# Two window-attention blocks on one TensorE queue: a longer lag between scores and transposes, turned rows behind the first scores, another order of the last outputs, fewer fillers

## The chip, the cores and the metric

The program runs on the 8 cores of one Trainium2 chip. Each core computes one of eight images and needs nothing of the others. The time is that of the slowest core, in microseconds (us). A core has TensorE (matmuls and transposes, writing to PSUM), VectorE, ScalarE, GpSimd and SyncE, which here issues most of the transfers. Each engine works through its own queue in order; they wait for one another by counters (semaphores).

## The reference, cut to what matters

Four layers follow one another on x of shape (8, 16, 16, 192), all in float32. The first and the last are window attention with a projection and an MLP; the second is a small gated bottleneck; the third mixes Fourier modes. The change touches the first and the last:

```python
xn = _layernorm(x, ln1_g, ln1_b)
# padded to 28 x 28, cut into four windows of 14 x 14
qkv = xw.reshape(Bw, N, C) @ qkv_w + qkv_b           # N = 196, 12 heads of 16
attn = q * HEAD_DIM ** (-0.5) @ k.transpose(0, 2, 1)
rel_h = jnp.einsum('bhwc,hkc->bhwk', r_q, Rh)
rel_w = jnp.einsum('bhwc,wkc->bhwk', r_q, Rw)
attn = attn.reshape(-1, WS, WS, WS, WS) + rel_h[..., :, None] + rel_w[..., None, :]
attn = jax.nn.softmax(attn.reshape(-1, N, N), axis=-1)
out = (attn @ v) ... @ proj_w + proj_b
x1 = shortcut + xu
return x1 + gelu(_layernorm(x1) @ mlp_w1 + mlp_b1) @ mlp_w2 + mlp_b2
```

## The kernel before, in words

An image has 16 x 16 tokens, so of the four windows one is full of real tokens and three are borders with 28, 28 and 4 real tokens. Attention is done in 8 pairs of 2 units each, 16 units (`PAIRS`). Six pairs hold the full window, one unit a head: pair 0 is heads of parity 0 in slot 0, pair 1 parity 1 in slot 0, pairs 2 and 3 the two parities in slot 2, pair 5 and pair 7 those in slot 1. Pairs 4 and 6 hold the borders and the corner of all heads.

The path of a unit runs over three engines. TensorE makes the scores of a pair (`scores`, L514 for full windows, L531 and L520 for borders) into one of four PSUM banks a unit. VectorE takes the maxima (`maxima_dve`, L739). ScalarE takes the exponentials with their sums (`exponentials_act`, L895, two instructions a unit and a read of the sum after each). TensorE transposes the result (`transposes`, L550, four a unit) into one of two PSUM banks, one for even and one for odd units. ScalarE saves the even units, VectorE the odd ones (`save_pt`, L363). Then TensorE multiplies by the values. Border units are divided by their sums before the transposes, half by VectorE and half by GpSimd (L744); the sums of full units are inverted (L759), widened by GpSimd (L766), turned by TensorE (`turn_inverse`, L566), copied by ScalarE (`copy_inverse_act`, L785) and multiplied into the outputs by VectorE (`save_outputs_dve`, L792).

The outputs come in three quads of four heads: quad 0 from pairs 0 and 1, quad 1 from pairs 2 and 3, quad 2 from pairs 5 and 7 (`outputs_full`, L575), each with its borders (`outputs_border`, L590), and the corners of all (`outputs_corner`, L602). The projection (L610) adds the quads for two tiles of 128 tokens. Its sum is added to the residual by VectorE (L837), which begins the second norm.

Ahead of the pairs lies the front (`front_pe`, `front_dve`, `front_act`): norm, transposes of the tokens (L253), saves (L259 by ScalarE, L264 by VectorE), query and key products (L440), relative position products (L453), value products (L462), and two sets of turned relative rows, one for each parity (`turned`, L489, 8 matmuls each). VectorE adds the turned rows to the masked queries, one place of parity and slot at a time in the order `Q_ORDER` (`queries_dve`, L701). Scores of a full pair need their place. Values of the border windows are made on TensorE (`border_values_pe`, L475) and saved by ScalarE (`border_values_act`, L886).

The order on every engine is written out by hand. `attention_pe` goes through the pairs: scores of pair p, then the transposes of pair p-1, with outputs in between; scores wait until the exponentials of pair p-2 have freed their banks. `keep_warm` issues matmuls whose result is not used, on zeros (L190); each is two records in the trace, as is each float32 matmul. Two such groups stand at the start: 16 ahead of the first transposes and 3 behind them. In the first block VectorE also clears `rel_tok[1]` (L723), once, ahead of the save of the norm.

## Time and profile before

| | |
|---|---|
| median of 3 runs | 143.05 us (142.82 to 143.16) |
| profiled execution | 142.34 us |
| span of its slowest core, core 4 | 140.6 us |
| spans of all cores | 138.2 to 140.6 us |
| busy: TensorE, ScalarE, VectorE, GpSimd | 126.7, 75.7, 66.1, 39.6 us |
| chain that ended last | TensorE 69%, ScalarE 15%, VectorE 9%, issue 4% |
| of it, fillers (L190) and exponentials (L895) | 11% and 10% |
| mean granted TensorE clock by core | 0.951 to 0.975 |

The span runs from the first to the last instruction of a core; a little time lies outside it. TensorE's busy time holds 24.0 us of fillers. The granted clock is a share of full speed. A row of the timeline gives start, duration, engine, line, operation, tiles with shapes, and in brackets how long the engine stood idle before and what released it. With a count (x8) a row covers that many instructions, and its duration is their busy time together. A row of a stretch gives its start and end, its length, the busy time (and count) of TensorE's matmuls, TensorE's weight loads, VectorE, ScalarE and GpSimd, the mean granted clock, the share of the DMA engines and GB/s.

### The profile page before, as it was taken

The page shows a single profiled execution, that of the slowest core. Times are in us where ns is not written, and L with a number is a line of the kernel's source. Part 1 is how long each engine was busy: PE and PEld are TensorE (multiplying, and loading weights), DVE is VectorE, ACT ScalarE, POOL GpSimd, SP SyncE. Part 2 cuts the span into 40 slices and gives each one's busy share as a digit, 9 for nine tenths or more (in the row PEclk, how much of TensorE's full clock was granted, in tenths as well). Part 3 has the DMA queues.
Part 4 walks back from the last instruction along what each step waited for, and adds up shares of the span by engine and source line. Part 5 has one row for each costly group of instructions (what it writes and reads, how often), then busy time and mean ns, then how long its engine had stood idle before and what let it go on. Part 6 is the DMA issues. An engine that isn't in the chain of part 4 may idle for free.

```text
span 140.6 us, 3465 instructions; the slowest of 8 cores (138.2 to 140.6 us)
## 1 busy us (share of the span) xinstructions
PE 126.7 (90%) x1368; PEld 104.2 (74%) x1368; DVE 66.1 (47%) x172; ACT 75.7 (54%) x235; POOL 39.6 (28%) x95
## 2 busy tenths in 40 slices
PE   7999997897769989998999999999798959997993
PEld 7988983664559668997778998895465648786992
DVE  5823259666862280034302570518768683264002
ACT  4166619979764228351527028635997775515520
POOL 8970261105221039306900002600113251003000
PEclk9999999999985799999999999999999995599999
DMA  4656890000099400169200000000000000000001
GB/s 97 176 112 113 198 201 24 2 5 0 12 196 232 110 4 5 36 126 232 83 0 5 0 0 0 5 0 0 2 5 0 5 0 5 2 0 5 0 0 56
DMA packets 5860, 7.21 MB, mean 51 GB/s; under 512 B 658, under 2 KB 4498, under 8 KB 5844
## 3 DMA queue, kind: packets, MB, share of 16 engines
q1 hardware_dynamic: 5700, 6.89, 21.8%
q8 instruction: 11, 0.18, 0.5%
q10 hardware_dynamic: 144, 0.10, 0.2%
q14 instruction: 5, 0.04, 0.1%
HBM read 6.79 MB, written 0.20 MB: 50 GB/s over the span
## 4 chain that ended last, share of the span: by engine, by line
PE 69%; ACT 15%; DVE 9%; issue 4%; POOL 1%; POOLq 0%; ACTq 0%
PE ps L190 11%; ACT probs L895 10%; PE ps L669 8%; PE ps L550 7%; PE ps L440 5%; PE ps L662 5%; PE ps L489 5%; PE ps L575 4%; PE ps L610 4%; ACT probsT L363 3%; DVE neg_max L739 2%; PE ps L453 2%; PE ps L462 2%; PE ps L531 2%; DVE x_n L247 2%
## 5 line engine op out<-in xcount | busy, mean ns | idle before, releaser
L895 ACT ACTIVATE probs<-ps,neg_max 112x196 f32<-112x196 f32 (+1 forms) x64 | 26.7, 434 | 10.8 <-DVE neg_max L739 10.6
L190 PE MATMUL ps<-idle_operand 128*128 128x128 f32 x166 | 24.0, 300 | 1.0 <-DVE idle_operand L1217 1.0
L550 PE MATMUL ps<-constants_and_vectors,probs 112*98 112x112 f32 (+1 forms) x128 | 20.0, 293 | 4.6 <-ACT probsT L363 2.1
L190 PEld LDWEIGHTS ps<-idle_operand 128*128 128x128 f32 x166 | 22.6, 214 | 1.7 <-DVE idle_operand L1217 1.0
L550 PEld LDWEIGHTS ps<-constants_and_vectors,probs 112*98 112x98 f32 (+1 forms) x128 | 13.6, 138 | 11.0 <-ACT probs L895 6.3
L739 DVE TENSOR_REDUCE neg_max<-ps 112x2 f32<-112x392 f32 (+1 forms) x32 | 16.8, 557 | 3.5 <-PE ps L531 2.1
L363 DVE COPY probsT<-ps 98x448 f32<-98x448 f32 (+1 forms) x16 | 10.2, 637 | 8.0 <-PE ps L550 8.0
L895 ACT ACTIVATION_READ_ACCUMULATOR probs<-ps,neg_max 112x1 f32 (+1 forms) x64 | 13.6, 213 | 0.0
L200 ACT ACT_TABLE_LOAD x9 | 11.5, 1283 | 1.3 <-PEq L1295 1.1
L669 PE MATMUL ps<-xnT,L_w 96*128 96x256 f32 x48 | 11.8, 382 | 0.0
L363 ACT COPY probsT<-ps 98x448 f32<-98x448 f32 (+1 forms) x16 | 8.8, 548 | 3.7 <-PE ps L550 3.7
L514 PE MATMUL ps<-k_pair,q_pair 64*112 64x196 f32 x96 | 10.7, 347 | 0.0
L848 DVE TENSOR_TENSOR x_res<-x_res,ps 128x192 f32<-128x192 f32 x4 | 1.4, 349 | 17.9 <-PE ps L662 17.9
L919 ACT ACTIVATE hT<-ps,constants_and_vectors 128x256 f32<-128x256 f32 x12 | 5.7, 471 | 7.4 <-PE ps L669 7.4
L669 PEld LDWEIGHTS ps<-xnT,L_w 96*128 96x128 f32 x48 | 8.8, 190 | 1.2 <-ACT xnT L259 0.3
L228 ACT ACTIVATE L_ln_std<-L_ln_moments,epsilon 128x1 f32<-128x1 f32 x8 | 2.4, 295 | 12.9 <-DVE L_ln_moments L223 12.9
L662 PE MATMUL ps<-L_w,hT 128*128 128x192 f32 x48 | 9.1, 326 | 0.0
L701 DVE SCALAR_TENSOR_TENSOR q_pair<-ps,constants_and_vectors,q_pair 128x256 f32<-128x256 f32 x12 | 5.4, 477 | 7.7 <-PE ps L489 7.7
L744 POOL TENSOR_SCALAR probs<-probs,border_inv 128x196 f32<-128x196 f32 x8 | 6.7, 840 | 8.0 <-DVE border_inv L749 7.6
L259 ACT ACTIVATE xnT<-ps,constants_and_vectors 96x256 f32<-96x256 f32 x5 | 2.8, 561 | 11.3 <-PE ps L253 11.3
L766 POOL COPY inverse_by_head_columns<-inv 112x128 f32<-112x128 f32 x12 | 3.2, 302 | 19.1 <-DVE inv L759 19.1
L662 PEld LDWEIGHTS ps<-L_w,hT 128*128 128x128 f32 x48 | 8.3, 190 | 0.4
(112 smaller groups left out, 205.9 us busy)
## 6 DMA issues: line engine op xcount, KB each, us to landing
L_w<-in_L_conv_mlp_w SPq DMA_DIRECT2D x4, 576.0 KB, 8.4
L_w_qkv<-in_L_qkv SPq DMA_DIRECT2D x2, 528.0 KB
k_pair<-in_key_onehot SPq DMA_DIRECT2D x6, 98.0 KB, 2.6
L_w_proj<-in_L_proj SPq DMA_DIRECT2D x2, 288.0 KB, 5.4
L_rel_pos<-in_L_rel_pos SPq DMA_DIRECT2D x16, 24.5 KB, 2.3
vectors_along_channels<-in_along SPq DMA_DIRECT2D x1, 384.0 KB, 4.8
dft<-in_dft SPq DMA_DIRECT2D x1, 288.0 KB, 5.2
idft<-in_idft SPq DMA_DIRECT2D x1, 288.0 KB, 6.3
```

Of the source, the lines that this page charges most:

```text
L190: nc.tensor.matmul(ps[:, bank, 0:128], idle[:, :], idle[:, :], start=True, stop=True)
L200: nc.scalar.activation(unused[:, n:n + 1], epsilon[:, 0:1], function)
L363: copy(probsT[:, u, 0:cols], PT[u][:, 0:cols]).then_inc(pt_saved[by_vector(u)], 1)
L440: mm = nc.tensor.matmul(ps[:, banks[part], 0:TOK], w_qkv[0:CH + 1 - k, k, at + 128 * part:at + 128 * part + 128], xnT[0:CH + 1 - k, k, :], ...
L489: mm = nc.tensor.matmul(dst, rel_tok[m][:, b, par, :, :].rearrange("p e k -> p (e k)"), ident, start=m == 0 and b == 0, stop=m == 1 and b ...
L514: mm = nc.tensor.matmul(S[bank][0:QHALF, t, :], q_pair[rows, par, slot, QHALF * t:QHALF * t + QHALF], k_pair[rows, slot, 0, :], start=True ...
L550: mm = nc.tensor.transpose(PT[u][:, at:at + q], probs[0:q, u % RING, t, HALF * k:HALF * k + HALF], start[0:q, 0:q])
L662: return nc.tensor.matmul(ps[:, Y_BANKS[t], 0:C], hT[:, f, 128 * t:128 * t + 128], w2[:, f, :], start=f == 0, stop=f == FT - 1)
L669: mm = nc.tensor.matmul(ps[:, H_BANKS[f % 3], 0:TOK], w1[:, k, 128 * f:128 * f + 128], xnT[0:CH, k, :], start=k == 0, stop=k == 1)
L739: nc.vector.tensor_reduce(neg_max[0:rows, u % RING, :], S[s_bank(u)][0:rows, :, :], AXX, ALU.max, negate=True).then_inc(max_done, 1)
L744: op(probs[:, u % RING, t, :], probs[:, u % RING, t, :], border_inv[:, u % RING, t:t + 1], None, ALU.mult).then_inc(border_ready[t], 1)
L895: ex = nc.scalar.activation(probs[0:rows, u % RING, t, :], S[s_bank(u)][0:rows, t, :], ACT.Exp, bias=neg_max[0:rows, u % RING, t:t + 1], a ...
```

## The change

It reorders four engines' queues and removes some fillers; no computation is added or dropped.

- `Q_ORDER` puts the place (parity 0, slot 1) second and (parity 1, slot 0) third.
- The second set of turned rows leaves the front and stands behind the scores of pair 0. VectorE's second query addition follows: pair 0's maxima, three queries, pair 1's maxima, two queries.
- From pair 2 on, the transposes on TensorE are those of pair p-2 behind the scores of pair p. Border outputs of quads 0 and 1 are split by the transposes of units 12 and 13; the full outputs of quad 2 stand ahead of the last turn of the inverse and of the first projection products.
- ScalarE saves unit u-3 behind the exponentials of each odd unit u, and the border values go behind unit 3. VectorE saves unit 2p-3 in pair p and normalises border units ahead of the maxima of the pair after.
- In the first block 11 fillers instead of 16 and 2 instead of 3; VectorE clears `rel_tok[1]` behind the save of the norm.

```diff
-Q_ORDER = [(0, 0), (1, 0), (0, 1), (0, 2), (1, 2), (1, 1)]
+Q_ORDER = [(0, 0), (0, 1), (1, 0), (0, 2), (1, 2), (1, 1)]
...
-                keep_warm(3, REL_BANKS[1])
+                keep_warm(2 if first else 3, REL_BANKS[1])
...
                 turned(pe, 0)
-                turned(pe, 1)
...
                 if u == 1:
-                    pe.wait_ge(q_ready, Q_ORDER.index((0, 2)) + 1)
+                    pe.wait_ge(q_ready, max(Q_ORDER.index((0, slot)) for slot in range(3)) + 1)
...
             def attention_pe(pe):
                 scores(pe, 0)
+                turned(pe, 1)
                 scores(pe, 1)
                 border_values_pe(pe)
-                for pair in range(1, len(PAIRS)):
-                    if pair > 1:
-                        scores(pe, pair)
-                    if pair == 3:
-                        pe.wait_ge(v_saved, 4)
-                    if pair == 5:
-                        outputs_full(pe, 1)
-                    if pair == 7:
-                        for quad in range(2):
-                            pe.wait_ge(inv_copied, quad + 1)
-                            outputs_border(pe, quad).then_inc(pv_done, 1)
-                    transposes(pe, 2 * pair - 2)
-                    transposes(pe, 2 * pair - 1)
-                    if pair == 3:
-                        outputs_full(pe, 0)
-                    if pair in (4, 6):
-                        turn_inverse(pe, pair // 2 - 2)
-                transposes(pe, UNITS - 2)
+                scores(pe, 2)
+                pair_transposes(pe, 0)
+                scores(pe, 3)
+                pair_transposes(pe, 1)
+                scores(pe, 4)
+                pair_transposes(pe, 2)
+                pe.wait_ge(v_saved, 4)
+                outputs_full(pe, 0)
+                scores(pe, 5)
+                pair_transposes(pe, 3)
+                turn_inverse(pe, 0)
+                scores(pe, 6)
+                pair_transposes(pe, 4)
+                pe.wait_ge(q_ready, len(Q_ORDER))
+                outputs_full(pe, 1)
+                turn_inverse(pe, 1)
+                scores(pe, 7)
+                pair_transposes(pe, 5)
+                pe.wait_ge(inv_copied, 1)
+                outputs_border(pe, 0).then_inc(pv_done, 1)
+                transposes(pe, 12)
+                pe.wait_ge(inv_copied, 2)
+                outputs_border(pe, 1).then_inc(pv_done, 1)
+                transposes(pe, 13)
+                pair_transposes(pe, 7)
                 outputs_corner(pe).then_inc(corner_done, 1)
                 pe.wait_ge(o_saved, 1)
                 outputs_border(pe, 2)
-                transposes(pe, UNITS - 1)
+                outputs_full(pe, 2).then_inc(pv_done, 1)
                 turn_inverse(pe, 2)
                 pe.wait_ge(proj_loaded, 16 * len(proj_loads))
                 for quad in range(2):
                     pe.wait_ge(o_saved, quad + 1)
                     projection(pe, 0, [quad])
-                outputs_full(pe, 2).then_inc(pv_done, 1)
...
                 if first:
                     for tile in (xnT, x_win):
                         nc.vector.memset(tile[CH:CH + 1, 0, :], 1.0).then_inc(ones_set, 1)
-                    nc.vector.memset(rel_tok[1][:, :, :, :, :], 0.0).then_inc(rel_zeroed[1], 1)
                 dve.wait_ge(start_loaded, 16)
                 N1.save_dve(dve)
+                if first:
+                    nc.vector.memset(rel_tok[1][:, :, :, :, :], 0.0).then_inc(rel_zeroed[1], 1)
...
                 queries_dve(dve, 0)
-                queries_dve(dve, 1)
...
             def attention_dve(dve):
-                for pair in range(len(PAIRS)):
+                maxima_dve(dve, 0)
+                maxima_dve(dve, 1)
+                for n in range(1, 4):
+                    queries_dve(dve, n)
+                maxima_dve(dve, 2)
+                maxima_dve(dve, 3)
+                for n in range(4, 6):
+                    queries_dve(dve, n)
+                for pair in range(2, len(PAIRS)):
+                    borders = 2 * pair - 2 in BORDERS
+                    if pair == 5:
+                        invert_dve(dve, 1)
+                    if borders:
+                        normalise_border_dve(dve, 2 * pair - 2)
                     maxima_dve(dve, 2 * pair)
-                    if 2 * pair - 1 in BORDERS:
+                    if borders:
                         normalise_border_dve(dve, 2 * pair - 1)
                     maxima_dve(dve, 2 * pair + 1)
-                    for n in (2 * pair + 2, 2 * pair + 3):
-                        if n < len(Q_ORDER):
-                            queries_dve(dve, n)
-                    if pair and pair < 7:
-                        save_pt(nc.vector.tensor_copy, dve, 2 * pair - 1)
-                    if pair in (2, 4):
-                        invert_dve(dve, pair // 2 - 1)
-                    if 2 * pair in BORDERS:
-                        normalise_border_dve(dve, 2 * pair)
+                    save_pt(nc.vector.tensor_copy, dve, 2 * pair - 3)
+                    if pair == 3:
+                        invert_dve(dve, 0)
                 save_outputs_dve(dve, 0)
-                save_outputs_dve(dve, 1)
                 save_pt(nc.vector.tensor_copy, dve, UNITS - 3)
                 invert_dve(dve, 2)
+                save_outputs_dve(dve, 1)
+                save_pt(nc.vector.tensor_copy, dve, UNITS - 1)
...
                 for u in range(UNITS):
                     exponentials_act(act, u)
-                    if u == 1:
+                    if u == 3:
                         border_values_act(act)
-                    if u == 10:
+                    if u >= 3 and u % 2:
+                        save_pt(nc.scalar.copy, act, u - 3)
+                    if u == 11:
                         copy_inverse_act(act, 0)
-                    if u == 14:
+                    if u == 13:
                         copy_inverse_act(act, 1)
-                    if u >= 2 and not by_vector(u - 2):
-                        save_pt(nc.scalar.copy, act, u - 2)
...
-                keep_warm(16, 5)
+                keep_warm(11, 5)
```

## Rows read from the trace of the kernel before

**Rows 1.** Cores: span and mean granted TensorE clock of two of them.

```profile
core 4: 140.6 us, clock 0.951
core 7: 139.2 us, clock 0.974
```

**Rows 2.** Stretches: busy time by engine, granted clock; core 4 (two), then core 0.

```profile
40.80:44.20 3.40, 3.07 (x90) 2.64 (x90) 1.26 (x4) 1.64 (x6) 0.53 (x2) 0.50 0.90 229
44.20:47.60 3.40, 3.40 (x24) 2.10 (x23) 0.64 (x2) 1.81 (x3) 0.00 (x0) 0.50 0.84 182
...
38.20:39.80 1.60, 0.01 (x2) 0.00 (x0) 1.32 (x5) 1.55 (x9) 1.25 (x2) 1.00 0.47 146
39.80:42.60 2.80, 2.46 (x89) 2.02 (x91) 1.64 (x4) 1.72 (x6) 0.12 (x1) 1.00 0.90 157
```

**Rows 3.** Timeline of TensorE, core 0: first scores, first MLP products, both blocks.

```profile
19.47 1.66 PE L514 MATMUL ps<-k_pair,q_pair 64*112 64x196 f32 x16
...
50.80 2.83 PE L669 MATMUL ps<-xnT,L_w 96*128 96x256 f32 x12
...
92.69 1.66 PE L514 MATMUL ps<-k_pair,q_pair 64*112 64x196 f32 x16
...
126.54 2.83 PE L669 MATMUL ps<-xnT,L_w 96*128 96x256 f32 x12
```

**Rows 4.** Timeline of the front: four rows of core 4, then three of core 7.

```profile
1.04 6.49 PE L190 MATMUL ps<-idle_operand 128*128 128x128 f32 x32 [1.04 <-DVE idle_operand L1217]
...
4.57 1.09 DVE L247 TENSOR_SCALAR x_n<-x_res,L_ln_moments,L_ln_rstd 128x192 f32<-128x192 f32 x1
...
8.09 0.54 DVE L264 TENSOR_SCALAR xnT<-ps,constants_and_vectors 96x256 f32<-96x256 f32 x1 [0.58 <-PE ps L253]
...
8.73 3.70 PE L440 MATMUL ps<-xnT,L_w_qkv 97*128 97x256 f32 x16
...
6.05 1.11 DVE L247 TENSOR_SCALAR x_n<-x_res,L_ln_moments,L_ln_rstd 128x192 f32<-128x192 f32 x1
...
8.10 0.91 DVE L723 MEMSET rel_by_token_cols<- 128x1024 f32 x1 [0.28 <-issue]
8.93 0.36 DVE L264 TENSOR_SCALAR xnT<-ps,constants_and_vectors 96x256 f32<-96x256 f32 x1
```

**Rows 5.** Timeline of the first pairs in the first block, core 0.

```profile
17.79 0.48 DVE L701 SCALAR_TENSOR_TENSOR q_pair<-ps,constants_and_vectors,q_pair 128x256 f32<-128x256 f32 x1 [2.57 <-PE ps L489]
...
19.57 0.48 DVE L701 SCALAR_TENSOR_TENSOR q_pair<-ps,constants_and_vectors,q_pair 128x256 f32<-128x256 f32 x1 [1.30 <-PE ps L489]
...
20.43 1.04 DVE L739 TENSOR_REDUCE neg_max<-ps 112x2 f32<-112x392 f32 x2 [0.38 <-PE ps L514]
21.03 0.42 ACT L895 ACTIVATE probs<-ps,neg_max 112x196 f32<-112x196 f32 x1 [3.75 <-DVE neg_max L739]
...
22.65 0.96 ACT L886 COPY v_win<-ps 28x192 f32<-28x192 f32 x3
...
24.45 0.53 ACT L363 COPY probsT<-ps 98x448 f32<-98x448 f32 x1
24.86 0.44 ACT L895 ACTIVATE probs<-ps,neg_max 112x196 f32<-112x196 f32 x1
...
25.67 0.45 ACT L895 ACTIVATE probs<-ps,neg_max 112x196 f32<-112x196 f32 x1
```

**Rows 6.** Timeline of the last pairs in the first block, core 0.

```profile
40.88 0.59 ACT L363 COPY probsT<-ps 98x512 f32<-98x512 f32 x1 [1.12 <-PE ps L550]
...
41.77 0.42 ACT L895 ACTIVATE probs<-ps,neg_max 112x196 f32<-112x196 f32 x1
...
43.45 0.35 PE L566 MATMUL ps<-constants_and_vectors,inverse_by_head_columns 112*128 112x112 f32 x2
...
44.42 0.87 PE L575 MATMUL ps<-probsT,v_win 98*32 98x196 f32 x16
...
46.50 0.35 DVE L837 TENSOR_TENSOR x_res<-x_res,ps 128x192 f32<-128x192 f32 x1 [0.52 <-PE ps L610]
```

More of the change, by code:

```diff
@@ L612, in projection, with pair_transposes @@
                 return mm
+            def pair_transposes(pe, pair):
+                transposes(pe, 2 * pair)
+                transposes(pe, 2 * pair + 1)
             def attention_pe(pe):
                 scores(pe, 0)
+                turned(pe, 1)
                 scores(pe, 1)
                 border_values_pe(pe)
-                for pair in range(1, len(PAIRS)):
-                    if pair > 1:
-                        scores(pe, pair)
-                    if pair == 3:
-                        pe.wait_ge(v_saved, 4)
-                    if pair == 5:
-                        outputs_full(pe, 1)
-                    if pair == 7:
-                        for quad in range(2):
-                            pe.wait_ge(inv_copied, quad + 1)
-                            outputs_border(pe, quad).then_inc(pv_done, 1)
-                    transposes(pe, 2 * pair - 2)
-                    transposes(pe, 2 * pair - 1)
-                    if pair == 3:
-                        outputs_full(pe, 0)
-                    if pair in (4, 6):
-                        turn_inverse(pe, pair // 2 - 2)
-                transposes(pe, UNITS - 2)
+                scores(pe, 2)
[23 more added lines that the diff above has]
+                pair_transposes(pe, 7)
                 outputs_corner(pe).then_inc(corner_done, 1)
@@ L828, in attention_dve @@
                 save_corner_dve(dve, slice(0, QUADS - 1))
-                save_pt(nc.vector.tensor_copy, dve, UNITS - 1)
                 save_outputs_dve(dve, QUADS - 1)
```

## The prediction

> **What bounds the kernel now.** The chain of waits gives TensorE most of the span and ScalarE a good part. Where ScalarE enters the chain, both attention blocks alternate between the two: scores wait for exponentials, exponentials for maxima of scores. In the timeline the reader is to see such a wait of ScalarE, 1.12 us for transposes at 40.88 [rows 6], and in the stretches TensorE at work for 0.01 us out of 1.60 while the border outputs wait for the inverted sums [rows 2]. Behind the same stall core 4's granted clock stands at 0.50 from 40.8 to 47.6 us: of the two levels, 2.4 GHz and 1.2 GHz, the lower. Core 0 keeps 1.00 in that block [rows 2] and falls in its second. Over the eight cores 12 of 16 attention blocks have a fall, each 0.2 to 1.4 us after the end of this stall. Last I read the front: what delays the first products is the 32 records of filler on core 4 and VectorE's clearing of the relative rows on core 7 [rows 4].
>
> **Price of a fall.** From the first scores to the first MLP products core 0 needs 50.80 - 19.47 = 31.33 us in the block without a fall and 126.54 - 92.69 = 33.85 us in the block with one: 2.5 us [rows 3].
>
> **The front (first block only).** Five of 16 fillers go: 10 of 32 records, 10 x 6.49/32 = 2.0 us on core 4, where the transposes start right behind the fillers. There the second normalised tile is ready at 4.57 + 1.09 = 5.66 us, so the fillers (now to 1.04 + 22 x 0.203 = 5.5) give way to the data. The transposes then begin at 5.7 instead of 7.4, and the products at about 7.3 instead of 8.73: 1.4 us [rows 4]. On core 7 data come late: second tile ready at 6.05 + 1.11 = 7.16; VectorE clears the rows from 8.10 to 9.01 (idle 0.28 before it) and saves at 8.93. With the clearing behind the save, the save starts at 7.82 to 8.10; with 0.36 us for it (as on core 7) to 0.54 (as on core 4) it ends 0.65 to 1.1 us earlier. I take 0.75 [rows 4]. The moved clearing (0.91 us) lies in VectorE's later wait for the keys and costs nothing; without that cover it would cost 0.9. Removing one of the three later fillers saves nothing, as it lies beside the save.
>
> The fillers run at 0.20 us a record at the start (6.49/32) [rows 4] and come faster later in the kernel, so the clock comes up during them. The Trainium skill (TensorE: Matmul & The Clock Gate, Part 1) says that activity releases a throttled default, which speaks against cutting fillers; the slow first records agree. If on some core the clock rises later, part of the first products runs at half rate: with 3.6 us of products at 2.4 GHz I bound that loss by 0 and 3.6, take 0, since real transposes stand where fillers stood, and keep 1.3 as a bad case.
>
> **Attention, by a schedule on core 0's clock, with the front unmoved.** Terms: a pair of scores 0.92 us to its end (maxima start 20.43 - 19.47 = 0.96 after them), the next work 0.74 after its start (1.66 - 0.92); maxima 0.55, two in 1.04; the turned rows of one parity 1.78 (19.57 - 17.79), an estimated 0.17 more to the end of the last; a query 0.48; a unit's exponentials 0.81 (25.67 - 24.86); ScalarE's save 0.41 (24.86 - 24.45); border values 0.96 [rows 3, 5]. Between engines I add 0.04.
>
> First pair: query 17.79 to 18.27, scores at 18.31 instead of 19.47, maxima from 19.27, first exponentials at 19.87 instead of 21.03: 1.16 earlier. But the second turned rows now follow these scores (19.05 to 21.00), then the third query (21.04 to 21.52), second scores (21.56 to 22.48), maxima, third exponentials at 23.12. ScalarE had finished the first pair at 21.51: a new stall of 1.6 us. Then exponentials to 24.76, border values to 25.72, save, and the fifth unit starts at 26.18; before it started at 25.67 [rows 5]. So this part alone *loses* 0.5 us, as ScalarE has done the same work in both.
>
> From there the longer lag pays. Scores of pair p need the exponentials of pair p-2 and now stand ahead of those units' transposes, not behind those of the next pair. I followed ScalarE: it runs without a wait (units 4 to 9 with three saves: 6 x 0.82 + 3 x 0.42) to 32.4, waits 0.2 at unit 11, where maxima stand behind a border normalisation, and does units 12 to 15 with two saves and two copies of inverses by 39.3. Before, unit 15 began its second half at 41.77 and ended at 42.2 [rows 6]. Waits like the 1.12 us have gone, the second turned rows' stall remains: ScalarE gains 2.9 us.
>
> Tail: the save of unit 12 now stands behind the last exponentials (39.3 to 39.9); transposes of 14 and 15 to 40.9, VectorE's save to 41.6. Then the last outputs at 41.61. Before, these came at 44.42 and the residual addition at 46.50, 2.08 us; now the turn of the last inverse and the first two projection products stand behind them, which took 44.42 - 43.45 = 0.97 us ahead of them, with 0.08 for a start more: the addition comes at 41.61 + 3.13 = 44.74 [rows 6]. So 1.1 of the 2.9 us is given back and **1.76 us a block** stays. Bounds: with every unit at 0.79 or at 0.90 us (contention that single units show) 1.2 to 2.3.
>
> What else moves: TensorE's added waits are met long before (queries are ready at about 24.4, the output parts need them at 34). SyncE's seven transfers behind the last scores start about a microsecond earlier and are wanted after 60 us: nothing. Reuse of the eight probability buffers waits for transposes that are then four units old. VectorE's saves of odd units come one pair later; the transposes of units 9 and 13 wait for them some 0.4 and 0.7 us, inside the schedule.
>
> **The clock.** TensorE's longest stalls in the new schedule are 1.3 us (26.7 to 28.0, full scores and transposes on either side) and 0.7 and 0.4 us in the tail, where the old order has 1.6 us between two groups of border outputs; these are now split by transposes. So I expect no falls: 2.5 us less in each block that had one [rows 2, 3].
>
> A rule of the Trainium skill speaks against it: the same page (Part 4: PE-mode transpose) says that transposes do not count as busy for the clock. Much of the new tail is transposes. The row: core 0 goes through 39.80 to 42.60, mostly transposes, at clock 1.00 [rows 2]; so here the rule isn't borne out as it stands. By the rule the falls would remain (first rival).
>
> **Sum.** Core 7, whose data came late and which falls in the second block alone: 139.2 - 0.75 - 2 x 1.76 - 2.5 = 132.4. Core 4, which falls twice: 140.6 - 1.4 - 3.5 - 5.1 = 130.6 [rows 1]. So the slowest is no longer core 4 but one with late data. Outside the span lie 142.34 - 140.6 = 1.74 us: 134.1. The median of the runs is 143.05, 0.71 above the profiled execution; I give half of that back, as falls would no longer add to it: **134.5 us**, own range 132.6 to 136.
>
> **Rivals.**
> 1. *The clock still falls.* In the trace it fell in 12 of 16 blocks; the new 1.3 us stall is not much shorter than 1.6, and the tail has small border and corner products close together. Against: the stall lies among full products. One fall on the slowest core gives 137.0, one in each block 139.5.
> 2. *The longer lag wins nothing*: from unit 4 on ScalarE goes at the old pace because maxima, now behind queries and normalisations, become the bound; the 0.5 us loss stays in both blocks, the falls stay: 143.05 - 0.75 + 1.0 = 143.3. For it: VectorE runs more in this order before each maximum. Against: ScalarE's slack to the maxima is 0.6 us or more at most units.
> 3. *Slower: the clock falls twice in a block*, in the new stall at 26.7 and again in the tail. Each costs 2.5, four in all: 134.5 + 10 = 144.5. It decides if the first stall grows to the old one's length, that is by 0.3 us. Against: the old block's stalls of up to 0.9 us never brought a fall.
>
> **How the numbers follow.** Forecast 0.60; first rival 0.28; second 0.03; third 0.04; 0.05 for other ways to be faster (shorter than my own range, or a late first rise, +1.3). The range 132.6 to 139.6 holds the forecast and nearly all of the first rival, leaving out some 0.16. A measurement of this kernel tells about 0.2% from no change: faster 0.93, within 0.2% 0.03, slower 0.04.
>
> **What would show it.** First exponentials 1.16 us earlier after the turned rows, then ScalarE idle 1.6 us before the third unit; no wait of ScalarE over 0.3 us from unit 4 to 15; from first scores (old place) to the residual addition 25.3 us instead of 27.0; TensorE clock 1.00 through both blocks on all cores; core 7's first products at 8.6, core 4's at 7.3. A clock of 0.50 anywhere after 20 us, or a stall of TensorE above 1.5 us, makes the sum wrong.

## The result, and the profile after

| | before | after |
|---|---|---|
| median | 143.11 us (142.82 to 143.36, 4 runs) | 134.50 us (134.39 to 134.57, 4 runs) |
| profiled execution | 142.34 us | 134.51 us |
| slowest core, its span | core 4, 140.6 us | core 6, 132.7 us |
| spans of all cores | 138.2 to 140.6 us | 131.9 to 132.7 us |
| TensorE busy, ScalarE busy on the slowest core | 126.7, 75.7 us | 119.0, 75.1 us |
| mean granted TensorE clock by core | 0.951 to 0.975 | 1.000 on all eight |

The ratio is 0.9404 with a 95% interval of 0.9385 to 0.9422: 8.5 us faster, and 134.5 us was the time forecast. The sum behind it did not hold in all its terms, as the experiments show: some of its errors cancelled, so that the very figure came out is luck. In some runs, whatever the kernel, some cores show a lower clock than in the other runs and the time is longer; such runs are left out of the medians and ratios below.

The first view after, the page: the busy times, the clock over the 40 slices of the span, the chain that ended last, and two of the costly groups of instructions (line, engine, operation, count | busy, mean ns | idle time before them and what ended it).

```profile
span 132.7 us, 3441 instructions; the slowest of 8 cores (131.9 to 132.7 us)
...
PE 119.0 (90%) x1356; PEld 98.7 (74%) x1356; DVE 66.0 (50%) x172; ACT 75.1 (57%) x235; POOL 39.8 (30%) x95
...
PEclk9999999999999999999999999999999999999999
...
PE 69%; DVE 13%; ACT 10%; issue 3%; DMA 2%; POOL 1%; ACTq 0%; POOLq 0%
...
L915 ACT ACTIVATE probs<-ps,neg_max 112x196 f32<-112x196 f32 (+1 forms) x64 | 26.7, 453 | 9.1 <-DVE neg_max L752 9.1
...
L550 PE MATMUL ps<-constants_and_vectors,probs 112*98 112x112 f32 (+1 forms) x128 | 16.3, 267 | 2.4 <-ACT probsT L363 2.4
```

No slice has a clock below 9 tenths. TensorE's share of the chain is the old one, 69%; ScalarE's fell from 15% to 10%, and VectorE's rose from 9% to 13%.

Next the stretches of the tail of the first block (start:end, length, busy time and count of matmuls, weight loads, VectorE, ScalarE and GpSimd, granted clock, share of the DMA engines, GB/s), first two of core 4, which answer its two in [rows 2], then the two of core 0 about its longest stall there.

```profile
38.40:41.80 3.40, 2.65 (x106) 2.10 (x104) 2.05 (x6) 1.33 (x4) 0.53 (x2) 1.00 0.73 119
41.80:45.20 3.40, 3.40 (x29) 3.30 (x25) 1.73 (x6) 2.02 (x4) 0.00 (x0) 1.00 0.85 190
...
37.24:39.50 2.26, 1.52 (x41) 1.08 (x41) 1.77 (x5) 2.11 (x10) 0.37 (x1) 1.00 0.82 170
39.50:44.20 4.70, 4.70 (x118) 4.21 (x119) 2.00 (x8) 2.20 (x4) 0.52 (x2) 1.00 0.97 240
```

Core 4 had 0.50 in this part before and has 1.00 now.

The timeline of the first block on core 0 (start, duration, engine, line, operation, count, in brackets the idle time before and what released it). Its first rows answer [rows 5], the last ones [rows 6] and the MLP row of [rows 3].

```profile
17.52 0.92 PE L513 MATMUL ps<-k_pair,q_pair 64*112 64x196 f32 x8 [0.67 <-DVE q_pair L714]
18.36 1.16 PE L488 MATMUL ps<-constants_and_vectors,rel_by_token_rows 128*128 128x128 f32 x8
19.36 1.06 PE L488 MATMUL ps<-constants_and_vectors,rel_by_token_cols 128*128 128x128 f32 x8
21.09 0.92 PE L513 MATMUL ps<-k_pair,q_pair 64*112 64x196 f32 x8 [0.67 <-DVE q_pair L714]
...
19.07 0.42 ACT L915 ACTIVATE probs<-ps,neg_max 112x196 f32<-112x196 f32 x1 [2.69 <-DVE neg_max L752]
...
22.64 0.42 ACT L915 ACTIVATE probs<-ps,neg_max 112x196 f32<-112x196 f32 x1 [1.84 <-DVE neg_max L752]
...
25.67 0.43 ACT L915 ACTIVATE probs<-ps,neg_max 112x196 f32<-112x196 f32 x1
...
25.92 0.94 PE L550 MATMUL ps<-constants_and_vectors,probs 112*98 112x112 f32 x8 [0.47 <-ACT probsT L363]
27.55 0.57 PE L530 MATMUL ps<-k_pair,q_cols 64*32 64x196 f32 x16 [0.69 <-ACT probs L915]
...
36.49 0.53 ACT L363 COPY probsT<-ps 98x448 f32<-98x448 f32 x1 [0.43 <-PE ps L550]
...
39.50 0.94 PE L550 MATMUL ps<-constants_and_vectors,probs 112*98 112x112 f32 x8 [0.74 <-ACT probsT L363]
...
41.25 0.87 PE L575 MATMUL ps<-probsT,v_win 98*32 98x196 f32 x16
...
44.14 0.35 DVE L857 TENSOR_TENSOR x_res<-x_res,ps 128x192 f32<-128x192 f32 x1 [0.59 <-PE ps L610]
...
48.44 1.75 PE L682 MATMUL ps<-xnT,L_w 96*128 96x256 f32 x7
```

The reader is to see three things. The first scores now start ahead of the second turned rows, and ScalarE then stands idle for 1.84 us before its third unit. From there to the last exponentials it waits only once, 0.43 us at 36.49. And TensorE's longest stall in the tail is 0.74 us, no longer 1.6.

To set these times beside the schedule of the prediction, which left the front unmoved, add 0.90: the first products came at 9.11 on core 0 before and come at 8.21 now.

### The profile page after: what moved, and what is told of

Its sections match the earlier page's. It is cut to its first block, busy times and chain, and to the rows that moved or that the text cites. A ratio compares the mean times of both kernels' runs of the same rounds, so it can differ in the third digit from the quotient of the medians.

```text
span 132.7 us, 3441 instructions; the slowest of 8 cores (131.9 to 132.7 us)
## 1 busy us (share of the span) xinstructions
PE 119.0 (90%) x1356; PEld 98.7 (74%) x1356; DVE 66.0 (50%) x172; ACT 75.1 (57%) x235; POOL 39.8 (30%) x95
## 4 chain that ended last, share of the span: by engine, by line
PE 69%; DVE 13%; ACT 10%; issue 3%; DMA 2%; POOL 1%; ACTq 0%; POOLq 0%
PE ps L682 8%; ACT probs L915 7%; PE ps L550 6%; PE ps L190 6%; PE ps L488 6%; PE ps L440 6%; PE ps L675 5%; PE ps L513 5%; DVE x_n L247 4%; PE ps L575 4%; PE ps L610 3%; PE ps L453 3%; PE ps L462 2%; PE ps L530 2%; DVE L_ln_stats L221 2%
## 5 line engine op out<-in xcount | busy, mean ns | idle before, releaser
L915 ACT ACTIVATE probs<-ps,neg_max 112x196 f32<-112x196 f32 (+1 forms) x64 | 26.7, 453 | 9.1 <-DVE neg_max L752 9.1
L190 PE MATMUL ps<-idle_operand 128*128 128x128 f32 x154 | 21.9, 295 | 1.0 <-DVE idle_operand L1237 1.0
L190 PEld LDWEIGHTS ps<-idle_operand 128*128 128x128 f32 x154 | 20.5, 209 | 1.7 <-DVE idle_operand L1237 1.0
L550 PE MATMUL ps<-constants_and_vectors,probs 112*98 112x112 f32 (+1 forms) x128 | 16.3, 267 | 2.4 <-ACT probsT L363 2.4
L550 PEld LDWEIGHTS ps<-constants_and_vectors,probs 112*98 112x98 f32 (+1 forms) x128 | 12.2, 127 | 6.4 <-issue 3.5
L915 ACT ACTIVATION_READ_ACCUMULATOR probs<-ps,neg_max 112x1 f32 (+1 forms) x64 | 15.0, 235 | 0.0
L513 PEld LDWEIGHTS ps<-k_pair,q_pair 64*112 64x112 f32 x96 | 7.4, 172 | 5.2 <-issue 4.9
L440 PE MATMUL ps<-xnT,L_w_qkv 97*128 97x256 f32 (+1 forms) x32 | 7.4, 383 | 0.5 <-DVE xnT L264 0.4
```

What stands on the lines that cost most here:

```text
L190: nc.tensor.matmul(ps[:, bank, 0:128], idle[:, :], idle[:, :], start=True, stop=True)
L440: mm = nc.tensor.matmul(ps[:, banks[part], 0:TOK], w_qkv[0:CH + 1 - k, k, at + 128 * part:at + 128 * part + 128], xnT[0:CH + 1 - k, k, :], ...
L513: mm = nc.tensor.matmul(S[bank][0:QHALF, t, :], q_pair[rows, par, slot, QHALF * t:QHALF * t + QHALF], k_pair[rows, slot, 0, :], start=True ...
L550: mm = nc.tensor.transpose(PT[u][:, at:at + q], probs[0:q, u % RING, t, HALF * k:HALF * k + HALF], start[0:q, 0:q])
L915: ex = nc.scalar.activation(probs[0:rows, u % RING, t, :], S[s_bank(u)][0:rows, t, :], ACT.Exp, bias=neg_max[0:rows, u % RING, t:t + 1], a ...
```

## Experiments

Twelve kernels, all timed against the kernel before. The first five ask what the clock was worth and what made it fall, the next three what the front was worth, the last four what the order of attention was worth.

### The clock

**An earlier copy of the inverted sums**, in the kernel before:

```
-                    if u == 14:
+                    if u == 12:
                         copy_inverse_act(act, 1)
```

> The kernel before with one edit: ScalarE copies the second inverted sums behind the exponentials of unit 12 instead of 14, so that TensorE's 1.6 us stall between the first and the second border outputs goes or splits, while the order of scores, transposes and outputs stays. Theory (the stall is what brings the fall of the clock): no falls or few, 2.5 us less in each block of the slowest core that has one. Before, core 4 (140.6) falls twice and core 7 (139.2) once: without falls core 7 has 136.7, with 1.74 outside the span 138.4; the range of the theory is 137.5 to 139.5. Rival (the fall comes from the row of small products and transposes in the tail, whatever the stall): 143.1 within 0.5, the granted clock of the cores still below 1.00. A second rival (the stall only moves to another place of the same length): the same 143.1, with TensorE idle 1.6 us elsewhere in the tail.

138.8 us, ratio 0.9717 (0.9688 to 0.9747). Seven cores still show a clock below 1.00, 0.974 to 0.987 in the mean. The falls were in 8 of the 16 blocks instead of 12, and all are short: about 3.4 us at 0.50, where 9 of the 12 before lasted 6.8. TensorE's timeline and the stretches of core 6, which falls in both blocks:

```profile
40.22 1.00 PE L550 MATMUL ps<-constants_and_vectors,probs 128*98 128x128 f32 x8 [0.85 <-DVE probs L744]
41.71 0.66 PE L602 MATMUL ps<-probsT,v_win 98*32 98x4 f32 x45 [0.49 <-DVE probsT L363]
...
41.20:42.20 1.00, 0.51 (x47) 0.52 (x50) 0.50 (x2) 0.53 (x1) 0.44 (x2) 0.93 0.90 89
42.20:45.20 3.00, 3.00 (x56) 2.75 (x51) 0.96 (x3) 0.93 (x2) 0.09 (x1) 0.50 0.80 159
```

The one stall of 1.6 us has become two, 0.85 and 0.49, and the clock falls behind the second. So the time came near the theory's 138.4, but not for its reason: it is not the length of one stall alone that decides. Nor does a stall always bring a fall. The 0.85 us stand in all 16 blocks here and 8 fell; the 1.6 us stand in all 16 blocks of the kernel before and 12 fell. What tells these blocks apart is not shown.

**Fillers in the stall**, the old order kept. In the kernel before, behind the first border outputs (with 11 first, then with 5):

```
                             outputs_border(pe, quad).then_inc(pv_done, 1)
+                            if quad == 0:
+                                pe.wait_ge(pt_saved[by_vector(10)], saves(10, by_vector(10)))
+                                keep_warm(11, 4)
```

> The kernel before with one thing added: 11 filler products (128 columns each, about 0.12 us a record, 1.4 us together) on TensorE between the first and the second border outputs, where it stood idle for 1.6 us. The order of all other work stays. Theory (TensorE has too little to do in the stretch of stall, transposes and small products, and work in the stall alone is enough to hold the clock): no falls; 2.5 us less in each block of the slowest core that has one, core 7's 139.2 becomes 136.7, with 1.74 outside the span 138.4; cores that fell once come to 135.8. Rival (the transposes and small products behind the stall bring the fall, and the stall has no part in it): 143.0 within 0.5, granted clocks of 0.95 to 0.975 as before. Half-way (falls in some blocks, as where the stall was split in two of 0.85 and 0.49): 138.5 to 141.

140.7 to 144.8 us over its 12 runs, ratio 0.9905 (0.9849 to 0.9961, from two of them): no price for the falls can be read from it, because the filler was sized wrong. Core 0's and core 2's timelines and a stretch of core 0:

```profile
38.13 2.72 PE L190 MATMUL ps<-idle_operand 128*128 128x128 f32 x22
...
50.91 1.05 PE L190 MATMUL ps<-idle_operand 128*128 128x128 f32 x7 [2.14 <-issue]
...
52.00:55.20 3.20, 3.20 (x14) 2.92 (x13) 0.54 (x1) 2.05 (x3) 3.20 (x4) 0.50 0.02 5
```

Eleven fillers are 22 records and 2.72 us, 1.0 us more per block than the stall holds (first row, core 2). Something else came along: on core 0 TensorE stands still for 2.14 us inside a row of other fillers, for nothing that the profile shows, and 1.1 us behind that the clock falls, as the MLP begins. The tail itself had no fall in any of the 16 blocks of the profiled execution.

With 5 fillers:

> The kernel before with 5 filler products between the first and the second border outputs. With 11 of them the trace shows 22 records of 0.124 us, 2.72 us in a stall of 1.6, so they held the tail up by 1.0 us a block; 5 are 10 records, 1.25 us, and fit. Theory (work in the stall holds the clock, and the falls alone cost 2.5 us each): no falls in the tail, no stall of issue behind the block, slowest core 136.7, time 138.4. Rival (the order of before has another bound there, and without falls the time is given back): 140 to 142 with the clock at 1.00.

138.5 us, ratio 0.9705 (0.9659 to 0.9752). Two of its six runs, of 142.1 and 143.2 us, are not in these figures: two or three cores show 0.975 to 0.988 there. No trace shows where in the kernel, so that these fillers always prevent a fall is not shown. The timeline of core 0, its stretches at the times of [rows 2], and two cores:

```profile
38.12 1.38 PE L190 MATMUL ps<-idle_operand 128*128 128x128 f32 x10
39.78 0.46 PE L590 MATMUL ps<-probsT,v_win 98*32 98x28 f32 x32 [0.28 <-ACT inverse_image L788]
...
38.20:39.80 1.60, 1.32 (x14) 1.14 (x14) 1.32 (x5) 1.52 (x9) 1.25 (x2) 1.00 0.47 161
39.80:42.60 2.80, 2.47 (x91) 2.03 (x93) 1.60 (x4) 1.75 (x6) 0.12 (x2) 1.00 0.92 218
...
core 4: 136.1 us, clock 1.000
core 7: 135.7 us, clock 1.000
```

In the first stretch TensorE was at work for 0.01 us before and is for 1.32 now; the busy times of VectorE, ScalarE and GpSimd moved by 0.03 at most, and the second border outputs start at 39.78, 39.81 before. So this is the price of the falls by themselves: 143.0 to 138.5, **4.5 us** (4.2 by the ratio, which goes by the kernel before as it ran beside this one), about half of what the whole change brought. The stretch from 39.80 holds the same transposes and small products as before, and its clock stays at 1.00, as in both blocks on all cores of the profiled execution. So these transposes by themselves do not bring a fall. The rule of the Trainium skill weighed in the prediction (TensorE: Matmul & The Clock Gate, Part 4: PE-mode transpose) says that transposes do not count as busy. It may still be why a stall among them brings a fall; no run put other work in their place, so this stays open.

**The stall put back into the changed kernel:**

```
-                    if u == 13:
+                    if u == 15:
                         copy_inverse_act(act, 1)
```

> The changed kernel with ScalarE's copy of the second inverted sums moved from behind the exponentials of unit 13 to behind the save that follows unit 15, so that TensorE again waits some 1.7 us between the border outputs (transposes of unit 12 stay between them). The wait itself delays the last transposes by an estimated 1.2 us a block (from 39.97 and 40.4 to 41 and 41.6 on core 6's clock). Theory (a long stall in the tail brings the falls): falls in most blocks of most cores, 134.5 + 2.4 + 2.5 to 5 = 139.4 to 141.9, granted clocks of 0.95 to 0.975. Rival (the new order with its full outputs and transposes on either side holds the clock even so): 136 to 137.5 with the clock 1.00.

142.9 us, ratio 1.0017 (0.9971 to 1.0063): the whole gain is gone. Core 0's stall, its stretch, and three cores:

```profile
39.69 0.50 PE L590 MATMUL ps<-probsT,v_win 98*32 98x28 f32 x32 [1.61 <-ACT inverse_image L798]
...
40.30:49.50 9.20, 9.07 (x121) 7.63 (x121) 2.71 (x9) 2.34 (x4) 0.52 (x2) 0.50 0.76 174
...
core 0: 141.7 us, clock 0.940
core 1: 137.4 us, clock 0.975
core 2: 135.2 us, clock 1.000
```

One line moved, and the clock falls in 9 of the 16 blocks. The three cores give prices: no fall 135.2, one 137.4, two 141.7, of which core 0's first is the longest fall seen (the stretch shows 9.20 us of it); core 4, with two shorter ones, has 139.8. It came out 1 us above the upper end of the theory. The wait cost 1.4 us a block instead of the estimated 1.2 (next run), and that one fall cost 3.6 us instead of 2.5: from the first products to the first MLP products core 0 takes 45.38 us, core 2, without a fall, 41.80.

**The same stall with fillers in it:**

```
                 transposes(pe, 12)
+                pe.wait_ge(pt_saved[by_vector(11)], saves(11, by_vector(11)))
+                keep_warm(5, 6)
                 pe.wait_ge(inv_copied, 2)
```

> The changed kernel with the late copy of the second inverted sums (which brought a stall of 1.61 us and falls in 9 of 16 blocks) and 5 filler products in that stall, 10 records or 1.25 us. Theory (the falls come from TensorE's idle stretch, whatever the order): no falls, every core at the 135.2 that the undisturbed cores of the kernel with the stall show, with 1.8 outside the span 137.0; so that of the 8.4 us that the stall cost, some 2.5 are the wait and 5.9 the clock. Rival (small products behind a late copy bring the falls): 141 to 143 as without fillers.

137.3 us, ratio 0.9626 (0.9589 to 0.9663), clock 0.998 to 1.000 in every run. Core 0 and its stretches:

```profile
38.30 1.38 PE L190 MATMUL ps<-idle_operand 128*128 128x128 f32 x10 [0.23 <-DVE probsT L363]
...
37.90:39.50 1.60, 1.37 (x12) 1.19 (x10) 0.68 (x2) 1.60 (x8) 0.00 (x0) 1.00 0.69 140
39.50:47.00 7.50, 7.01 (x166) 6.11 (x165) 3.73 (x12) 2.62 (x6) 0.53 (x2) 1.00 0.86 201
```

Of the 8.4 us that the stall cost, 142.9 - 137.3 = 5.6 are the clock and 137.3 - 134.5 = 2.8 the wait. In both orders of work, then, the falls go when the idle stretch is filled (but for the two runs above), and in the new order they come when it is opened.

### The front

**The old front on the changed kernel:**

```
-                keep_warm(2 if first else 3, REL_BANKS[1])
+                keep_warm(3, REL_BANKS[1])
...
+                    nc.vector.memset(rel_tok[1][:, :, :, :, :], 0.0).then_inc(rel_zeroed[1], 1)
                 dve.wait_ge(start_loaded, 16)
                 N1.save_dve(dve)
-                if first:
-                    nc.vector.memset(rel_tok[1][:, :, :, :, :], 0.0).then_inc(rel_zeroed[1], 1)
...
-                keep_warm(11, 5)
+                keep_warm(16, 5)
```

> The changed kernel with the front as before: 16 and 3 fillers instead of 11 and 2, and VectorE clears the relative rows before it saves the normalised tiles. Theory (the front edits gave the slowest core what its first products gained, 0.56 us on core 6 and 0.90 on core 0): 0.5 to 1.2 us slower than changed, 135.0 to 135.7. Rival (the slowest core waits for late data, and the front's edits are hidden on it): 134.5 within 0.2. No fall of the clock in either.

135.7 us (135.0 to 136.0), ratio 0.9489 (0.9465 to 0.9513): 1.2 us above the changed kernel, at the theory's upper end. VectorE and TensorE on core 2, the one with the latest first products (9.35; the latest of the changed kernel is 8.55, on core 6):

```profile
8.06 0.91 DVE L736 MEMSET rel_by_token_cols<- 128x1024 f32 x1 [0.28 <-issue]
8.89 0.36 DVE L264 TENSOR_SCALAR xnT<-ps,constants_and_vectors 96x256 f32<-96x256 f32 x1
9.35 1.32 PE L440 MATMUL ps<-xnT,L_w_qkv 97*128 97x256 f32 x5 [1.07 <-issue]
```

It is the picture of core 7 before [rows 4]: the clearing runs for 0.91 us, and the save starts as it ends.

**Only the fillers as before** (the two `keep_warm` lines of the edit above, the clearing left behind the save):

> The changed kernel with 16 and 3 fillers as before, but the relative rows still cleared behind the save. It splits the 1.2 us that the front edits together were worth. Theory (on a core whose data come late the fillers are hidden, and what counts is VectorE's clearing): 134.5 to 134.8. Rival (the fillers end behind the normalised tile also on the slowest core): 135.2 to 135.7, all or most of the 1.2 us.

134.8 us, ratio 0.9441 (0.9407 to 0.9474): within the uncertainty of the changed kernel's 134.5. The fillers are worth at most a few tenths; the clearing carries the other 1.0.

**The new front on the kernel before with 5 fillers in the stall** (the edits of the front in the change, no others):

> The kernel before with the same 5 fillers in the stall and the changed kernel's front (11 and 2 first fillers, relative rows cleared behind the save). It puts a price on the front alone where no fall blurs it. Theory (clearing behind the save gives the slowest core 1.0 us, the first fillers 0.2): 1.0 to 1.2 us below the kernel with the 5 fillers, 137.2 to 137.5. Rival (my term for a core with late data, 0.75): 137.6 to 137.8. What then remains to 134.5 is the new order of attention, 2.7 to 3.0 us or 1.35 to 1.5 a block.

136.9 us, ratio 0.9604 (0.9571 to 0.9637): 1.6 us below the kernel with the 5 fillers, more than either expected, though the intervals of the two ratios allow 0.6 to 2.3. All its cores lie between 134.3 and 135.0. In the two profiled executions the slowest cores are 1.1 us apart (136.1 and 135.0), and core 0's first products 0.89 (9.10 and 8.21), as the theory has it; the rest of the 1.6 is not explained. What is left to 134.5, 2.4 us or **1.2 a block**, is the order of attention and the tail.

### The order of attention

The medians of two kernels differ by chance by some tenths. A sharper measure is the time from the first products of a block to its first MLP products, which the late data of a core do not touch. On core 0 of the profiled executions it is, in us (without a fall the other cores lie within 0.2):

| kernel | first block | second block |
|---|---|---|
| before | 41.69 | 44.21, with a fall |
| before, with 5 fillers and the new front | 41.73 | 41.60 |
| changed | 40.23 | 40.51 |
| second turned rows in front | 39.35 | 39.60 |
| earlier save of unit 12 | 40.00 | 40.27 |
| both | 39.24 | 39.33 |
| old order of the last outputs | 40.48 | 40.50 |

So order and tail are worth 1.5 us in the first block and 1.1 in the second.

**The second turned rows back in front of the first scores**, in the changed kernel:

```
-Q_ORDER = [(0, 0), (0, 1), (1, 0), (0, 2), (1, 2), (1, 1)]
+Q_ORDER = [(0, 0), (1, 0), (0, 2), (0, 1), (1, 2), (1, 1)]
...
                 turned(pe, 0)
+                turned(pe, 1)
...
                 scores(pe, 0)
-                turned(pe, 1)
...
                 queries_dve(dve, 0)
+                queries_dve(dve, 1)
...
-                for n in range(1, 4):
-                    queries_dve(dve, n)
+                queries_dve(dve, 2)
...
-                for n in range(4, 6):
+                for n in range(3, 6):
```

> The changed kernel with the second turned rows back in front of the first scores, and the second query taken by VectorE before the first maxima; all else as changed. Theory (the turned rows behind the first scores cost ScalarE more than the earlier first scores give: 0.5 us a block as predicted, 0.9 us as the trace after shows by exponentials of unit 4 at 26.57 against 25.67 on the same clock): 1.0 to 1.8 us faster than changed, 132.7 to 133.5. Rival 1 (TensorE is the bound of the block and what ScalarE waits here is made up later): 134.5 within 0.2. Rival 2 (the first scores, 1.16 us later, push the whole block): 1 to 2 us slower, 135.5 to 136.5, ScalarE idle before the first exponentials and nowhere less later.

132.5 us, ratio 0.9271 (0.9257 to 0.9285): 2.0 us faster than the changed kernel, 1.0 a block (0.9 by the table). Core 0, the first scores, the first exponentials, and the group of all exponentials:

```profile
18.57 1.66 PE L514 MATMUL ps<-k_pair,q_pair 64*112 64x196 f32 x16
...
20.14 0.42 ACT L915 ACTIVATE probs<-ps,neg_max 112x196 f32<-112x196 f32 x1 [3.75 <-DVE neg_max L753]
...
24.34 0.53 ACT L363 COPY probsT<-ps 98x448 f32<-98x448 f32 x1
...
L915 ACT ACTIVATE probs<-ps,neg_max 112x196 f32<-112x196 f32 (+1 forms) x64 | 26.6, 452 | 7.5 <-DVE neg_max L753 7.5
```

ScalarE begins 1.07 us later than in the changed kernel (20.14 against 19.07), but then does four units without a wait and is at its first save at 24.34 instead of 25.24, 0.90 earlier. Its idle time ahead of exponentials falls from 9.1 to 7.5 us. Of the parts of the change that were undone by themselves, this is the one that costs time.

**An earlier save of unit 12**, in the changed kernel:

```
-                    if u >= 3 and u % 2:
+                    if 3 <= u < UNITS - 1 and u % 2:
                         save_pt(nc.scalar.copy, act, u - 3)
+                    if u == UNITS - 2:
+                        save_pt(nc.scalar.copy, act, UNITS - 4)
```

> The changed kernel with one edit: ScalarE saves the transposes of unit 12 behind the exponentials of unit 14, not behind those of unit 15. Theory (TensorE waits 0.74 us for this save at 39.50 and then has only the last transposes, the corner and the last outputs left): the save lies in a gap of ScalarE or shifts unit 15's exponentials by 0.4 us while the transposes of unit 14 go ahead of them; 0.3 to 0.5 us a block, 133.5 to 133.9. Rival (the exponentials of unit 15 become 0.4 us later and are the last thing that the transposes wait for): no change, 134.5 within 0.2, TensorE's wait moves from the save to the exponentials.

134.0 us, ratio 0.9376 (0.936 to 0.9392): 0.5 us below the changed kernel, the theory's figure. The two intervals overlap a little, but the table says the same: 0.23 and 0.24 us less in the two blocks. TensorE's 0.74 us wait for ScalarE's save at 39.50 has become a wait of 0.38 for VectorE's:

```profile
39.65 0.56 PE L550 MATMUL ps<-constants_and_vectors,probs 112*98 112x112 f32 x4 [0.38 <-DVE probsT L363]
```

**Both together:**

> The changed kernel with the second turned rows in front of the first scores and the save of unit 12 behind the exponentials of unit 14. Theory (two independent waits: 2.0 and 0.5 us by their own runs): 132.0. Rival (with the turned rows in front ScalarE runs closer to TensorE in the tail, and the early save delays exponentials that the transposes then wait for): 132.5 within 0.2, the same as with the turned rows alone. Clock 1.00 in both.

132.1 us, ratio 0.926 (0.9228 to 0.9292): the fastest kernel here, 2.4 us below the changed one, and the theory's figure. Against the turned rows alone it is 0.4 us lower in the median, which these intervals do not tell from nothing. The table shows a gain in both blocks, 0.11 and 0.27 us (in the first 0.24 to 0.29 on six other cores): the two waits add up nearly in full.

**The old order of the last outputs**, in the changed kernel:

```
-                outputs_full(pe, 2).then_inc(pv_done, 1)
                 turn_inverse(pe, 2)
...
                     projection(pe, 0, [quad])
+                outputs_full(pe, 2).then_inc(pv_done, 1)
```

> The changed kernel with the last outputs behind the turn of the last inverse and the first two projection products again, as before the change. Theory (TensorE is busy without a gap from the corner on, so the last outputs come 0.24 + 0.8 us later, and what follows them is 0.81 us shorter, 2.08 instead of 2.89): 0.2 us a block slower, 134.8 to 135.1. Rival (the order of the tail is worth more, as the saves of the last outputs then lie bare): 135.5 or more. Rival on the other side (it gives back 0.8 us, the order lost): 133.

134.7 us in the median, ratio 0.9465 (0.9415 to 0.9515; one run of 136.5 is among them, in which one core shows 0.987): no difference that can be told from the changed kernel. By the table the first block is 0.25 us longer and the second the same. Core 0, the last outputs and the residual addition:

```profile
41.64 0.87 PE L575 MATMUL ps<-probsT,v_win 98*32 98x196 f32 x16
...
43.72 0.35 DVE L857 TENSOR_TENSOR x_res<-x_res,ps 128x192 f32<-128x192 f32 x1 [0.52 <-PE ps L610]
```

From outputs to addition it is 2.08 us again, as before the change [rows 6], against 2.89: most of what the outputs win in place they lose behind them.

## Why the prediction came out as it did

The time was met by a sum whose terms were off on both sides. Put side by side, from 143.0 to 134.5 along the kernels measured:

| term | predicted | measured |
|---|---|---|
| falls of the clock | 140.6 - 136.7 = 3.9, and 0.35 of the median | 143.0 - 138.5 = 4.5 (4.2 by the ratios) |
| front | 0.75 | 138.5 - 136.9 = 1.6 (1.4 by the ratios, 1.2 where it is taken out of the changed kernel) |
| order of attention and tail, two blocks | 3.5 | 136.9 - 134.5 = 2.4 (2.9 by the ratios, 2.6 by core 0's blocks) |
| sum | 8.5 | 8.5 |

**The clock: right.** No fall in either block on any core. It is the largest term, and the two pairs of kernels with the stall open and filled show it from both sides. The reason given, the 1.6 us between two groups of border outputs, holds with a limit: two shorter stalls around small products (0.85 and 0.49) brought falls too. Where exactly the line runs stays open. Nor do all falls cost the 2.5 us that the prediction read off core 0: on core 1 before, the second block's fall is half as long (3.4 us at 0.50) and costs 1.0 (42.66 us from the first products to the first MLP products, against 41.63 on core 3, which has no fall there). Cores 7 and 4, from which the sum was made, have only long ones. The first rival, falls that remain, is out by the clock, and so is the third, falls twice in a block: the stall at 26.7 us, on which it hung, came shorter than its 1.3 us and in two pieces.

**That stall: wrong.** The step missed that the transposes of unit 2 wait for ScalarE's save of unit 0, which now stands behind unit 3 and the border values. The wait comes as 0.47 us at 25.92 and 0.69 at 27.55 instead of 1.3 in one piece. In the tail the forecast of 0.4 and 0.7 us for units 9 and 13 missed as well: both start without a wait, and the transposes behind unit 13 wait 0.74 us for ScalarE's save of unit 12, whose place behind the last exponentials the schedule had.

**The first pairs: the mechanism right, the size half.** The part was predicted to lose 0.5 us a block and lost 0.9 to 1.0 by the kernel that undoes it. The trace shows where, on the prediction's clock: fifth unit at 25.67 + 0.90 = 26.57, predicted 26.18, before 25.67 [rows 5]. Four small terms make it up. TensorE waits 0.67 us for a query each time, where the schedule had 0.04 + 0.48 + 0.04 = 0.56, twice: 0.22. The turned rows came 0.84 us after the scores' start, not 0.74: 0.10. They took 19.36 + 1.06 - 18.36 = 2.06 us, not 1.95: 0.11. Together 0.43, and all of it is in the chain that sets ScalarE's third unit, whose wait came as 1.84 us instead of 1.6.

**ScalarE from the fifth unit on: right.** From there to the end of the last exponentials it took 38.74 - 25.67 = 13.07 us; the schedule had 39.3 - 26.18 = 13.1. One wait, of 0.43 us at a save, is longer than the 0.3 that was said to be the most. The second rival, no gain from the longer lag, falls with it.

**The tail: nearly right.** Last outputs to residual addition took 44.14 - 41.25 = 2.89 us, against 3.13. The addition came at 45.04 on the prediction's clock, 44.74 forecast. That gives 1.46 us for core 0's first block instead of 1.76, and from its first products to its first MLP products the same: 50.80 - 9.11 = 41.69 before [rows 3], 48.44 - 8.21 = 40.23 now. The second block gained less, 41.60 - 40.51 = 1.1, and the sum had 1.76 for each.

**The front: right on the core with late data, wrong on core 4.** The first products start 0.65 to 1.1 us earlier by the forecast for late data, and did so on core 0 by 0.90; on core 7 they come at 8.21, forecast 8.6. On core 4 the 1.4 us came out as 0.69:

```profile
1.04 4.26 PE L190 MATMUL ps<-idle_operand 128*128 128x128 f32 x22 [1.04 <-DVE idle_operand L1237]
...
6.86 0.54 DVE L264 TENSOR_SCALAR xnT<-ps,constants_and_vectors 96x256 f32<-96x256 f32 x1
...
8.04 1.75 PE L440 MATMUL ps<-xnT,L_w_qkv 97*128 97x256 f32 x7 [0.94 <-DMA L_w_qkv<-in_L_qkv]
```

The fillers end at 5.30 and the save at 7.40, but then TensorE waits for the weights to land. That transfer had been hidden before, and the step left it out: it asked what delays the products and not what is late next. It cost the forecast nothing, since core 4 no longer sets the time: it has 132.1 and not 130.6, and all cores now end within 0.8 us. On the slowest core it was the clearing that counted, with 1.0 us where 0.75 was put. The bad case, first products at half rate, did not come: they take 3.71 us on core 0 now, 3.70 on core 4 before. The granted clock does not show the rise during the fillers that the prediction took from their slow records: on core 4 before it reads 1.00 from the first record on. Why those records are slow stays open.

## What to carry to other kernels

Where a row of small products meets a stall of TensorE, price the clock first: read the granted clock of the stretch behind the stall, and put a few fillers into it before anything is reordered. Here 5 filler products, at no cost in the schedule, were worth about as much as the new order of attention and the new front together (4.5 against 4.0 us). When a move pulls one step forward and pushes another behind it, follow the one pushed back to its first reader: the first exponentials came a microsecond earlier here, and the third ones paid for it.

## What the runs showed of the hardware

A fall of the clock outlasts its cause by far and by differing amounts: 3.4 us at 0.50 behind the two short stalls, 6.8 in most blocks of the kernel before, and once more than 9.2 us behind the stall of 1.61 us in the changed order, with TensorE at work for 9.07 us of the 9.20 shown. The same stall brings a fall in some blocks and in others none. A filler product of this kernel is two records of 0.12 to 0.14 us, so a count of calls sizes it wrong by two. And with 22 more records per block TensorE's issue stopped once behind the first block's attention, inside a row of instructions that wait for nothing: for 0.25 to 2.1 us on all eight cores, 1.9 or more on four. With 10 more records it did not. The profile shows no releaser, and the cause was not pursued.
